# Layer norm application on GpSimd instead of VectorE in a one-layer language-model tower

### Which function is being tuned?

```python
def _layernorm(x, axis=-1, eps=1e-05):
    m = jnp.mean(x, axis=axis, keepdims=True)
    v = jnp.var(x, axis=axis, keepdims=True)
    return (x - m) / jnp.sqrt(v + eps)

h = take(emb_weight, x) + lora_rows @ lora_B.T * 2      # (8, 512, 256)
h = h + attention(_layernorm(h))    # 16 heads of 128, 8 key heads, head rms norm, rope, causal
h = h + experts(_layernorm(h))      # 8 experts, top 2 by a softmaxed gate
return h
```

### What does the change do?

GpSimd raises the variance to -0.5 instead of 0.5 and writes the inverse root at once to `rstd`; the two reciprocals a norm on VectorE are gone. The four instructions that subtract the mean and multiply by `rstd` are issued by GpSimd, with the same operation and tiles, at steps 5 and 6 of the group, which in GpSimd's order is behind the second head root (`head_rms(n + 1, 1)`) and ahead of `norm_heads(n + 1, 2)`. The half tile has two more columns, of -0.5.

```diff
-        half = sb("half", [P, 6])
+        half = sb("half", [P, 8])
...
         def _(pool):
-            nc.gpsimd.memset(half[:], 0.5).then_inc(s_half, 1)
+            nc.gpsimd.memset(half[:, 0:6], 0.5).then_inc(s_half, 1)
+            nc.gpsimd.memset(half[:, 6:8], -0.5).then_inc(s_half, 1)
...
                 pool.wait_ge(s_var, 2 * e + pair + 1)
-                nc.gpsimd.tensor_tensor(std[:, rows], std[:, rows], half[:, 0:2], ALU.pow).then_inc(s_std, 1)
+                nc.gpsimd.tensor_tensor(rstd[:, rows], std[:, rows], half[:, 6:8], ALU.pow).then_inc(s_rstd, 1)
+
+            def norm_apply(e, rows, pair):
+                pool.wait_ge(s_rstd, 2 * e + pair + 1)
+                for t in (2 * pair, 2 * pair + 1):
+                    nc.gpsimd.tensor_scalar(xn[:, t], rows[:, t], mv[:, t, 0:1], rstd[:, t:t + 1],
+                                            ALU.subtract, ALU.mult).then_inc(s_xn, 1)
...
                     if u in (2, 3) and norm_of(n):
                         norm_root(norm_of(n)[0], u - 2)
+                    if u in (5, 6) and norm_of(n):
+                        norm_apply(*norm_of(n)[:2], u - 5)
...
-            pool.wait_ge(s_half, 1)
+            pool.wait_ge(s_half, 2)
             for pair in range(2):
                 norm_root(0, pair)
+                norm_apply(0, emb[:, :, 0:D], pair)
...
             for pair in range(2):
                 norm_root(layer2(B - 1), pair)
+                norm_apply(layer2(B - 1), h[:, (B - 1) % 2], pair)
...
-            def norm_apply(e, rows, pair):
-                dve.wait_ge(s_std, 2 * e + pair + 1)
-                nc.vector.reciprocal(rstd[:, 2 * pair:2 * pair + 2], std[:, 2 * pair:2 * pair + 2])\
-                    .then_inc(s_rstd, 1)
-                dve.wait_ge(s_rstd, 2 * e + pair + 1)
-                for t in (2 * pair, 2 * pair + 1):
-                    nc.vector.tensor_scalar(xn[:, t], rows[:, t], mv[:, t, 0:1], rstd[:, t:t + 1],
-                                            ALU.subtract, ALU.mult).then_inc(s_xn, 1)
...
                         norm_stats(normed[0], normed[1], u)
-                    if u in (4, 6) and normed:
-                        norm_apply(normed[0], normed[1], u // 2 - 2)
...
-            for pair in range(2):
-                norm_apply(0, emb[:, :, 0:D], pair)
...
-            for pair in range(2):
-                norm_apply(e, rows, pair)
```

### What does the profiler show before the change?

How to read it: one execution, slowest core, us unless ns; L and a number is a source line. 1 busy time by engine, 2 the same in 40 slices (tenths; PEclk the granted TensorE clock), 3 DMA queues, 4 the chain that set the end, 5 groups by cost and what they waited for, 6 DMA issues and landing times.

```text
span 1751.8 us, 31034 instructions
## 1 busy us (share of the span) xinstructions
PE 1593.6 (91%) x9376; PEld 1336.4 (76%) x9376; DVE 1332.1 (76%) x4031; ACT 1075.8 (61%) x3970; POOL 909.0 (52%) x1253
## 2 busy tenths in 40 slices
PE   4888999899989999899998999989999899999988
PEld 2767777778877887778877788777887778878876
DVE  5778888587777787778776887768787687787766
ACT  2766777566666566666566565656667565676640
POOL 4556555453564554654565554654545553565430
PEclk9899999999999999999999999999999999999999
DMA  3132234022210221112221122111230122211111
GB/s 108 63 97 85 73 141 155 31 73 73 85 59 28 74 97 61 62 49 73 73 85 38 51 96 85 49 62 49 73 109 31 56 73 73 85 49 49 73 49 48
DMA packets 23682, 124.46 MB, mean 71 GB/s; under 512 B 3024, under 2 KB 7520, under 8 KB 10720
## 3 DMA queue, kind: packets, MB, share of 16 engines
q1 hardware_dynamic: 21984, 118.02, 19.0%
q0 software_dynamic: 1536, 4.46, 0.8%
HBM read 105.69 MB, written 16.78 MB: 70 GB/s over the span
## 4 chain that ended last, share of the span: by engine, by line
PE 56%; DVE 17%; POOL 14%; ACT 6%; issue 5%; DMA 0%; SPq 0%; DVEq 0%; POOLq 0%
PE pj L881 8%; PE pj L883 7%; PE pj L882 7%; PE tp L964 6%; PE tp L945 4%; PE ov L883 4%; PE ov L882 4%; POOL ropeA L366 4%; PE ov L881 3%; POOL rms L374 3%; PE sc L882 3%; PE sc L883 3%; PE sc L881 2%; POOL ropeA L383 2%; DVE ropeB L640 2%
## 5 line engine op out<-in xcount | busy, mean ns | idle before, releaser
L366 POOL TENSOR_TENSOR ropeA<-ropeA,ropeB 128x384 f32<-128x384 f32 x256 | 259.9, 1015 | 378.8 <-DVE ropeB L640 378.1
L486 ACT ACTIVATE prob<-sc,nbias 128x128 f32<-128x128 f32 (+3 forms) x512 | 272.9, 533 | 210.9 <-DVE nbias L664 205.9
L499 ACT ACTIVATE pT<-tp 128x128 fp32r<-128x128 f32 (+3 forms) x512 | 227.9, 445 | 262.4 <-PE tp L964 259.4
L676 DVE TENSOR_TENSOR pT<-tp,pT 128x128 fp32r<-128x128 f32 (+3 forms) x512 | 249.5, 487 | 149.4 <-ACT pT L499 145.9
L390 POOL TENSOR_SCALAR prob<-prob,rsum 128x128 f32<-128x128 f32 (+3 forms) x384 | 190.8, 501 | 317.4 <-DVE rsum L670 310.5
L664 DVE CUSTOM_DVE_ANT_0 sc<-sc,mask_w 128x128 f32<-128x128 f32 (+3 forms) x512 | 247.1, 500 | 70.7 <-PE sc L883 68.3
L964 PE MATMUL tp<-ident_f,prob 128*128 128x128 f32 x1280 | 235.5, 284 | 49.7 <-DVE qkT L653 23.7
L964 PEld LDWEIGHTS tp<-ident_f,prob 128*128 128x128 f32 x1280 | 149.2, 142 | 123.9 <-POOL prob L390 69.3
L881 PE MATMUL pj<-W,ln1T 128*128 128x512 f32 x512 | 219.6, 429 | 22.9 <-DVE ropeB L640 19.0
L383 POOL TENSOR_TENSOR ropeA<-ropeA,rinv 128x384 f32<-128x384 f32 x256 | 210.8, 844 | 39.4 <-DVE rinv L647 38.8
L467 ACT ACTIVATE sq_junk<-pj 128x128 f32<-128x128 f32 x768 | 201.8, 277 | 24.4 <-PE pj L883 23.0
(11 more groups left out here) (118 smaller groups left out, 4039.0 us busy)
## 6 DMA issues: line engine op xcount, KB each, us to landing
W<-w_split SPq DMA_DIRECT2D x58, 1024.0 KB, 4.8
WE<-w_split SPq DMA_DIRECT2D x30, 1024.0 KB, 4.8
w_split<-W SPq DMA_DIRECT2D x8, 1024.0 KB, 6.5
staging<-in_w_slices SPq DMA_DIRECT2D x12, 512.0 KB, 4.1
w_split<-WE SPq DMA_DIRECT2D x4, 1024.0 KB, 5.5
out_h<-h SPq DMA_DIRECT2D x7, 512.0 KB, 3.0
staging<-in_wo SPq DMA_DIRECT2D x4, 512.0 KB, 4.3
emb<-in_table,idx_all POOLq DMA_INDIRECT x32, 3.0
```

The costliest lines, as they stand in the source:

```text
L366: nc.gpsimd.tensor_tensor(ropeA[:, t], ropeA[:, t], ropeB[:, t], ALU.add)\
L486: nc.scalar.activation(prob[:, u % 4, 0:w], sc[u % 2][:, 0:w], ACT.Exp, bias=nbias[:, u:u + 1], scale=-1.0, accum_out=rowsum[:, u:u + 1]). ...
L499: nc.scalar.activation(pT[:, u // NT, 0, 0:t + 1, t * P:(t + 1) * P], tp[u % 2][:, 0:t + 1, :], copy).then_inc(s_pTh, 1)
L676: nc.vector.tensor_tensor(pT[:, r, 1, 0:t + 1, cols], tp[u % 2][:, 0:t + 1, :], raw(pT[:, r, 0, 0:t + 1, cols]), ALU.subtract)\
```

### What were the times without the change?

| | before |
|---|---|
| median of 3 runs | 1758.67 us (1752.02 to 1760.46) |
| the profiled execution: its own time / its span | 1753.57 / 1751.8 us |
| granted TensorE clock in it | 0.987 |
| PE (TensorE) busy | 1593.6 us, 91% |
| DVE (VectorE) busy | 1332.1 us, 76% |
| ACT (ScalarE) busy | 1075.8 us, 61% |
| POOL (GpSimd) busy | 909.0 us, 52% |
| chain that ended last, by engine | PE 56%, DVE 17%, POOL 14%, ACT 6%, issue 5% |

### What happened to the run time?

Change in run time: +1.9%.

| | before | after |
|---|---|---|
| median | 1758.95 us (4 runs) | 1790.53 us (1789.11 to 1792.33, 4 runs) |
| ratio, 95% interval | | 1.0188, [1.0159, 1.0216] |
| the profiled execution: own time / span | 1753.57 / 1751.8 us | 1792.33 / 1790.5 us |
| granted TensorE clock in it | 0.987 | 0.974 |

What follows compares the result with a forecast made beforehand. TensorE, 91% busy, was taken to bound the kernel. The terms -3.3 + 1.7 - 1.4 - 0.9 summed to -3.9 us, 0.2%, giving 1754.8 us, range 1748 to 1762.

Steps and rivals of the forecast that it cites:

- the price of the moved instruction: GpSimd's four added tensor_scalars: 0.489 us each, 1.9 to 2.0 us a norm, 31 us in all.
- The wait: Second-norm groups: head scaling moves back some 1.6 us, past 1.4 us of slack; 0.2 to 0.3 us lost, seven times, +1.7 us.
- seven gains: Groups preparing the next batch: without VectorE's second pair the expert addition starts about 0.5 us earlier, seven times, -3.3 us.
- The end: Last norm, where VectorE is the chain: it loses one pair's work of 0.85 us, -0.9 us.
- The start: First norm: GpSimd applies the first pair while VectorE does the second pair's statistics, -1.4 us.
- counter-case: Applications slower beside VectorE's traffic, head scaling 1 us later in all fourteen groups: about 1769 us; slower by over 0.5%: 0.06.

Runs made afterwards that it cites:

- four mixed forms: The changed kernel with a different form for each of the four tiles, two with a subtraction and two with multiplications only; 1780.4 us, one run.
- the kernel with the late applications: The changed kernel with its four GpSimd applications moved behind the scaling of all heads; 1759.19 us, ratio 1.002 to the kernel before.

### Why was the prediction wrong?

**The main cause.** The kernel became slower, 1790.53 against 1758.95 us, because GpSimd takes 1.22 us for a `tensor_scalar` of 128 x 256 that subtracts, and four of them (4.83 us) stand ahead of the head scaling that TensorE waits for. With the same instructions behind the head scaling the kernel took 1759.19 us; at the old position, but with two multiplications that leave the mean out (0.478 us each), it took 1753.41 us; the kernel before, run beside these two, took 1755.22 us. Both, the dear form and the place, are needed for the loss.

**The step that failed: the price of the moved instruction.** The forecast put it at 0.489 us, from a GpSimd row that it called the same form and size. Size and opcode name were the same, the form was not: that row multiplies a tile by one scalar and by 1.0. Measured side by side, the forms with a subtraction that were tried take 1.15 us (one scalar) and 1.22 us (two scalars), the others 0.48 and 0.56 us. So a norm cost GpSimd 4.9 us and not 2.0 us. The profile shows no sign of it, as it names TENSOR_SCALAR for all of them; GpSimd subtracts nowhere in the kernel before, and the price should have been given as unknown.

**The wait was the one forecast, its size was not.** The forecast had GpSimd's head scaling, whose tile TensorE transposes next, pushed back past a slack of 1.4 us in the seven groups of the second norm, at 0.2 to 0.3 us each. With 1.9 us of work there, as forecast (the multiplying form), TensorE was idle 0.20 us a group and the seven lost 0.77 us in all. With 4.83 us it was idle 3.21 us and each lost 5.0 us on average: +35.3 us instead of +1.7.

**A step that was missing: the clock.** 3.2 us of idle time cost 5.0. Behind the wait TensorE's granted clock was 0.50, and the next transposes and six projections took 3.75 us instead of 2.04 in four of the seven groups, 3.03 to 3.19 us in the other three: 1.0 to 1.7 us of the 5.0. The rest, 0.2 to 0.7 us a group, is not placed. With four mixed forms of 3.2 us in that place TensorE was idle 1.65 us, and one group that kept its clock lost 1.63 us where the six others lost 2.88 to 3.20.

**A group left out.** Group 4 of the first batch, which prepares the second batch's first norm, has no expert products to hide the late head scaling, and lost 5.05 us (idle 4.09 us). The forecast took the seven groups 4 as seven gains; six gained.

**The gains.** Six groups 4 gained 0.85 us each, -5.1 us, where 0.5 us each were forecast: TensorE waited 0.37 us for the expert addition instead of 1.22 us, the whole length of the reciprocal and the pair that VectorE lost. The end gave -0.9 us, as forecast. The start was to give 1.4 us. With the subtraction TensorE's first projection came 1.1 us later than before (25.51 against 24.44), with the multiplying form 1.4 us earlier (23.06), so here too the price was off. Up to group 1 that was +1.2 and -2.3 us; the same start in the kernel with the late applications gave +0.2 us, so 1 us of these sums differs between executions.

**The rivals.** The forecast's counter-case was that the applications run slower than the row taken for them, that the head scaling lags by a further 1 us in all fourteen groups, and that TensorE waits: about 1769 us. The chain of waits came true, but the lag was 2.9 us more than forecast, cost time in eight groups and not in fourteen, and had another cause than VectorE's traffic. Busy time as such as the cause of the loss: refuted, as 985 us on GpSimd is the same in a kernel of 1759 us and in one of 1790 us. Where the 4.0 us come from by which the kernel of 1759 us lies above the one before is open; in its profiled execution they lie in the groups with the router products. Traffic of VectorE as the cause of the 1.22 us: refuted for all but one instruction, as the shortest subtracting row takes 1.204 us and multiplying rows at the same place 0.478 us. One exception is seen: in group 4 of the first batch the four took 5.72 us, with a row of 2.09 us; why is open.

### What carries over to other kernels?

Price a moved instruction by a row with the same arithmetic operations on the new engine, not by one that shares its opcode name and shape; where there is none, let the range hold a factor of two and a half. When work is put on an engine with free time, look for the next instruction in its order that the bounding engine waits for, and put the work behind that one: here this alone was worth 31 us. It did not make the move pay: at 1759.19 us the kernel was still 4.0 us above the one before. On GpSimd write a subtraction as an addition of the negated value where that is cheap to have (measured here as 0.56 against 1.22 us with the plain, not the negated, mean; the full norm in that form was not run).

### What did the runs show of the hardware?

GpSimd on fp32 128 x 256: `tensor_scalar` with multiplications or additions 0.48 us, with two per-partition scalars 0.55 to 0.56 us, with a subtraction 1.15 to 1.22 us. VectorE took 0.41 us (median) for the same subtract-and-multiply before the change. The Trainium skill's page "GPSIMD Engine Reference" (section "4.1 Engine selection") names VectorE as the engine for an elementwise add, multiply or maximum, and calls one-input work of that kind on GpSimd roughly line-rate. The 0.48 us rows, beside VectorE's 0.41 us, agree; the subtracting rows, at 1.15 to 1.22 us, are far from it, and for them the measurement decides.

The groups 3, with the router products of 8 columns, come in three lengths, about 27.8, 29.4 and 31.0 us for the same work (in the last batch 23.8 and 25.4). In the kernel before, windows of 31 us over such groups show a granted clock of 1.00, 0.94 and 0.89 for the three. Windows of such a group of 27.85 us in the kernel before, and of 31.0 us in the kernel with the late applications:

```profile
747.00:751.00 4.00, 4.00 (x26) 3.41 (x26) 0.23 (x1) 0.76 (x4) 0.81 (x2) 1.00 0.00 0
```

```profile
745.80:750.00 4.20, 4.20 (x21) 3.25 (x21) 0.00 (x0) 0.42 (x3) 0.62 (x2) 0.67 0.00 0
750.00:754.00 4.00, 4.00 (x13) 3.12 (x11) 2.72 (x8) 1.32 (x6) 1.24 (x2) 0.50 0.00 0
```

In the second, right behind the router products, the granted clock fell to 0.50 although TensorE shows busy. Before it fell, TensorE had been idle 1.5 us ahead of the embedding transposes and had, after transposes and projections, run the 24 narrow router products. The wait, in that kernel's timeline:

```profile
742.01 0.60 PE L902 MATMUL ov<-ident_f,emb 128*16 128x128 f32 x4 [1.50 <-DVE yT L686]
```

In the group of the kernel before, where the clock stayed at 1.00, TensorE had the same wait of 1.50 us and ran the same 24 products. Over the seven groups 3 of one execution this moved the time by up to 11 us between kernels that do the same there. What decides whether a group gets the fall was not tested, and a difference of a few microseconds between two of these kernels is not to be explained without looking at it.
